# Ten select columns per quad in place of twelve in a fused graph-network kernel

**Trace summary.** How to read it: one execution, slowest core, us unless ns; L and a number is a source line. 1 busy time by engine, 2 the same in 40 slices (tenths; PEclk the granted TensorE clock), 3 DMA queues, 4 the chain that set the end, 5 groups by cost and what they waited for, 6 DMA issues and landing times. The chain is left out here.

```text
span 1956.8 us, 40899 instructions
## 1 busy us (share of the span) xinstructions
PE 1450.5 (74%) x10162; PEld 1312.0 (67%) x10162; DVE 1683.6 (86%) x6214; ACT 1309.9 (67%) x6322; POOL 1131.1 (58%) x1203
## 2 busy tenths in 40 slices
PE   1356888888887747688887788765058988888887
PEld 1245788878886636587777777655047877777776
DVE  5266899999999726589999999999358999999998
ACT  0379889999993137689898899855145565555551
POOL 3477777777730067777776665000377777777730
PEclk7568999999998958899999999989578999999999
DMA  2112333333321221134554444324424555555644
GB/s 56 33 54 80 86 103 103 108 103 103 107 78 45 71 66 54 54 96 118 140 143 134 135 132 126 98 76 135 137 59 135 157 154 156 156 156 156 161 130 124
DMA packets 302435, 211.16 MB, mean 108 GB/s; under 512 B 29449, under 2 KB 283208, under 8 KB 302168
## 3 DMA queue, kind: packets, MB, share of 16 engines
q1 hardware_dynamic: 264248, 130.25, 23.6%
q0 software_dynamic: 37920, 77.74, 14.8%
HBM read 130.62 MB, written 77.25 MB: 106 GB/s over the span
## 5 line engine op out<-in xcount | busy, mean ns | idle before, releaser
L1906 POOL DMA_INDIRECT ec_raw<-x,src_col x391 | 369.3, 944 | 298.3 <-issue 295.9
L1382 POOL DMA_INDIRECT eb_raw<-sums,src_col x391 | 375.2, 960 | 282.5 <-issue 251.7
L1382 POOL DMA_INDIRECT ea_raw<-in_x,src_col x391 | 370.4, 947 | 140.0 <-issue 132.9
L1433 PE MATMUL eb_sum_ps<-eb_ring,eb_select 128*128 x1672 | 244.6, 301 | 80.9 <-issue 55.1
L1433 PEld LDWEIGHTS eb_sum_ps<-eb_ring,eb_select 128*128 128x128 f32 x1672 | 219.5, 207 | 103.0 <-issue 99.1
L1945 PE MATMUL ec_sum_ps<-ec_ring,ec_select 128*128 x1672 | 234.8, 292 | 64.0 <-DVE ec_stage L2093 46.8
L1945 PEld LDWEIGHTS ec_sum_ps<-ec_ring,ec_select 128*128 128x128 f32 x1672 | 210.1, 198 | 104.0 <-issue 98.0
L1433 PE MATMUL ea_sum_ps<-ea_ring,ea_select 128*128 x1672 | 227.9, 289 | 31.4 <-issue 19.7
L1433 PEld LDWEIGHTS ea_sum_ps<-ea_ring,ea_select 128*128 128x128 f32 x1672 | 208.5, 200 | 45.8 <-issue 42.9
L1977 ACT ACTIVATE ec_turned<-ec_turn_ps 128x512 f32<-128x512 f32 x98 | 58.6, 598 | 206.2 <-PE ec_turn_ps L1922 206.2
L1930 PE MATMUL ec_prod_ps<-w_l,ec_turned 128*128 128x256 f32 x784 | 190.8, 387 | 0.0
(11 more groups left out here) (284 smaller groups left out, 3894.9 us busy)
## 6 DMA issues: line engine op xcount, KB each, us to landing
sums<-ea_stage SPq DMA_DIRECT2D x98, 256.0 KB
x<-eb_stage SPq DMA_DIRECT2D x98, 256.0 KB
ec_stage<-x SPq DMA_DIRECT2D x196, 128.0 KB
eb_x_in<-in_x SPq DMA_DIRECT2D x97, 256.0 KB
out<-ec_stage SPq DMA_DIRECT2D x97, 256.0 KB
ea_raw<-in_x,src_col POOLq DMA_INDIRECT x391
eb_raw<-sums,src_col POOLq DMA_INDIRECT x391
ec_raw<-x,src_col POOLq DMA_INDIRECT x391
```

What stands on the lines that cost most here:

```text
L1382: nc.gpsimd.indirect_dma_start(out=raw[:, at * D:(at + 1) * D], out_offset=None, in_=source, in_offset=bass.IndirectOffsetOnAxis(ap=c.src_ ...
L1433: return pe.matmul(sum_ps[n % 2][:, r * D:(r + 1) * D], select[n % 2][:, 3 * r + j, :], ring[:, bass.ds(where, D)], **flags)
L1906: nc.gpsimd.indirect_dma_start(out=raw[:, at * D:(at + 1) * D], out_offset=None, in_=x2, in_offset=bass.IndirectOffsetOnAxis(ap=c.src_col[ ...
```

**Starting point.**

| | before |
|---|---|
| time, median of 3 | 1958.43 us |
| profiled execution: its own time, span | 1958.62 us, 1956.8 us |
| DVE busy | 1683.6 us (86%) |
| PE busy | 1450.5 us (74%) |
| ACT busy | 1309.9 us (67%) |
| POOL busy | 1131.1 us (58%) |
| mean granted clock of TensorE | 0.906 |

**Reference program.**

```python
h = jnp.maximum(_layernorm(x, axis=-1), 0.0)
x = x + _L0_gnn_ref(h, edge_index, edge_weight, W1, b1, W2, b2)   # two of these inside:
#   h = hyp_linear(x, W, b)                    # mobius_matvec, proj, mobius_add
#   msg = w[:, None] * logmap0(h)[src]
#   agg = jax.ops.segment_sum(msg, dst, num_segments=n_nodes)
#   hyp_act(proj(expmap0(agg)))
h = jnp.maximum(_layernorm(x, axis=-1), 0.0)
# _L1_gnn_ref:
msg_in = (edge_attr_2[:, :, None] * h[src][:, None, :]).reshape(n_edges, 256)
x = x + jax.ops.segment_sum(msg_in @ W.T + b, dst, num_segments=n_nodes)
```

**Change tried.** Eight columns per quad stand for two edge tiles of each of its four node tiles, and two spare columns stand for whichever node tiles of the quad need a third. The tables pass ranks the flagged tiles of a quad, writes ten columns of relative destinations, and gives PE two ring slots and two column offsets. A quad with more than two flagged tiles sets `c.slow`.

```diff
-SLOTS = 4 * PAIRS + 1
+WILD = 2
+SLOTS = 2 * 4 + 1 + 2 * WILD
-        self.dst_in_tile = sb("dst_in_tile", [P, COLS, PAIRS], F32)
+        self.rel = sb("rel", [P, COLS // 4, 2 * 4 + WILD], F32)
 # tables pass, PE
+                pe.wait_ge(flagged, 1)
+                for b in range(BLK):
+                    last = pe.matmul(bank[0][:, b * P:(b + 1) * P], c.ones[:, :], flag_diag[:, b, :], start=True, stop=True)
+                last.then_inc(flags_ps, 1)
 # tables pass, DVE, before it waits for the gathered rows
+                link(v.tensor_tensor(flag_diag[:, :, :], under(c.ident[:, :], BLK), over(packed[:, :, PAIRS], P), ALU.mult))
+                dve.sem_inc(flagged, 1)
...
+                dve.wait_ge(flags_ps, 1)
+                v.memset(rank[:, :, 0], 0.0)
+                link(v.tensor_copy(flag_row[:, :, :], bank[0][:, :].rearrange("p (q r) -> p q r", r=4)))
+                v.tensor_copy(rank[:, :, 1], flag_row[:, :, 0])
+                link(v.tensor_tensor(rank[:, :, 2], flag_row[:, :, 0], flag_row[:, :, 1], ALU.add))
+                link(v.tensor_tensor(rank[:, :, 3], rank[:, :, 2], flag_row[:, :, 2], ALU.add))
+                link(v.tensor_tensor(crowd[:, :], rank[:, :, 3], flag_row[:, :, 3], ALU.add))
+                link(v.tensor_scalar(crowd[:, :], crowd[:, :], float(WILD), None, ALU.is_gt))
+                link(v.tensor_reduce(bad[:, 3:4], crowd[:, :], X, ALU.add))
+                for w in range(WILD):
+                    v.scalar_tensor_tensor(out=pick[:, w], in0=rank[:, :, :], scalar=float(w), in1=flag_row[:, :, :],
+                                           op0=ALU.is_equal, op1=ALU.mult)
 # tables pass, DVE, its last part
-                for j in range(PAIRS):
-                    v.tensor_copy(c.dst_in_tile[:, :, j], bank[1 + j][:, :])
+                for j in range(2):
+                    v.tensor_copy(c.rel[:, :, 0:8].rearrange("p q (r j) -> p q r j", j=2)[:, :, :, j],
+                                  bank[1 + j][:, :].rearrange("p (q r) -> p q r", r=4))
+                for w in range(WILD):
+                    last = v.tensor_tensor(third[:, w], bank[3][:, :].rearrange("p (q r) -> p q r", r=4), pick[:, w], ALU.mult)
+                link(last)
+                link(v.tensor_reduce(third_rel[:, :, :], third[:, :, :, :], X, ALU.add))
+                v.tensor_scalar(c.rel[:, :, 8:8 + WILD].rearrange("p q w -> p w q"), third_rel[:, :, :], -1.0, None, ALU.add)
...
-                v.tensor_copy(row[:, :, 9:13], by_quad[:, :, :, 2])
+                for w in range(WILD):
+                    v.tensor_tensor(third_row[:, w], by_quad[:, :, :, 2], pick[0:1, w], ALU.mult)
+                    last = v.tensor_tensor(third_row[:, WILD + w], under(columns[:, :], COLS // 4), pick[0:1, w], ALU.mult)
+                link(last)
+                link(v.tensor_reduce(third_slot[:, :, :], third_row[:, :, :, :], X, ALU.add))
+
+                link(v.tensor_reduce(unused[:, :, :], pick[0:1, :, :, :], X, ALU.add))
+                link(v.tensor_scalar(unused[:, :, :], unused[:, :, :], -1.0, 1.0, ALU.mult, ALU.add))
+                for w in range(WILD):
+                    last = v.tensor_tensor(unused[:, w], unused[:, w], by_quad[:, :, 0, 0], ALU.mult)
+                link(last)
+                link(v.tensor_tensor(third_slot[:, 0:WILD], third_slot[:, 0:WILD], unused[:, :, :], ALU.add))
+                v.tensor_copy(row[:, :, 9:9 + 2 * WILD].rearrange("p q w -> p w q"), third_slot[:, :, :])
 # both edge-pass functions
-    select = [sb(f"select{i}", [P, 4 * 3, P]) for i in range(2)]
+    select = [sb(f"select{i}", [P, 2 * 4 + WILD, P]) for i in range(2)]
-                thirds = load(c.slot_row[0:1, n:n + 1, 9:13])
-                for r in range(4):
-                    pair(r, 2, thirds[r], start=False, stop=False)
+                where = load(c.slot_row[0:1, n:n + 1, 9:9 + WILD])
+                column = load(c.slot_row[0:1, n:n + 1, 9 + WILD:9 + 2 * WILD], 3 * D)
+                for w in range(WILD):
+                    pe.matmul(sum_ps[n % 2][:, bass.ds(column[w], D)], select[n % 2][:, 8 + w, :],
+                              ring[:, bass.ds(where[w], D)], start=False, stop=False)
-            rel = c.dst_in_tile[:, 4 * n:4 * n + 4, :].rearrange("p t j -> p (t j)")
-            v.tensor_tensor(select[n % 2][:, :, :], under(lane_ps[:, :], 12), over(rel, P), ALU.is_equal).then_inc(selected, 1)
+            v.tensor_tensor(select[n % 2][:, :, :], under(lane_ps[:, :], 2 * 4 + WILD), over(c.rel[:, n, :], P),
+                            ALU.is_equal).then_inc(selected, 1)
```

More of the change, by code:

```diff
@@ L185, in tables_pass @@
         packed = sb("packed", [P, BLK, 4])
-        bad = sb("bad", [P, 3])
+        flag_diag = sb("flag_diag", [P, BLK, P])
+        flag_row = sb("flag_row", [P, COLS // 4, 4])
+        rank = sb("rank", [P, COLS // 4, 4])
+        crowd = sb("crowd", [P, COLS // 4])
+        pick = sb("pick", [P, WILD, COLS // 4, 4])
+        third = sb("third", [P, WILD, COLS // 4, 4])
+        third_rel = sb("third_rel", [P, WILD, COLS // 4])
+        third_row = sb("third_row", [1, 2 * WILD, COLS // 4, 4])
+        third_slot = sb("third_slot", [1, 2 * WILD, COLS // 4])
+        unused = sb("unused", [1, WILD, COLS // 4])
+        columns = sb("columns", [1, 4])
+        before0 = sb("before0", [P, BLK])
+        bad = sb("bad", [P, 4])
         next0, span, lead, live, wide, far, near = (
@@ L206, in tables_pass @@
         need_ready = sem("need_ready")
+        flagged = sem("flagged")
+        flags_ps = sem("flags_ps")
         rows_out = sem("rows_out")
@@ L273, in _ @@
                     g.iota(node0[:, j, :], pattern=[[P * P, BLK]], base=P * j, channel_multiplier=P, **small)
+                g.iota(columns[:, :], pattern=[[D, 4]], base=0, channel_multiplier=0, **small)
                 g.iota(tile_no[:, :], pattern=[[P, BLK]], base=0, channel_multiplier=1, **small)
@@ L362, in _ @@
                 v.tensor_scalar(packed[:, :, 0:PAIRS], lap[:, :, :].rearrange("p j b -> p b j"), float(D), None, ALU.mult)
+                v.tensor_scalar(before0[:, :], node0[:, 0, :], -1.0, None, ALU.add)
                 link(v.tensor_scalar(packed[:, :, PAIRS], span[:, :], float(PAIRS - 1), None, ALU.is_ge))
                 dve.sem_inc(slots_ready, 1)
+                link(v.tensor_tensor(flag_diag[:, :, :], under(c.ident[:, :], BLK), over(packed[:, :, PAIRS], P), ALU.mult))
+                dve.sem_inc(flagged, 1)
                 for i in range(2):
@@ L382, in _ @@
                 link(v.tensor_tensor(bad[:, 2:3], bad[:, 0:1], bad[:, 1:2], ALU.add))
+                dve.wait_ge(flags_ps, 1)
[10 more added lines that the diff above has]
+                                           op0=ALU.is_equal, op1=ALU.mult)
+                link(v.tensor_tensor(bad[:, 2:3], bad[:, 2:3], bad[:, 3:4], ALU.add))
                 dve.wait_ge(cols_ps, 1)
@@ L392, in _ @@
                 dve.wait_ge(gathered, 16 * PAIRS * BLK)
-                for j in range(PAIRS):
-                    last = v.tensor_tensor(needed[:, j], needed[:, j], over(node0[:, 0, :], P), ALU.subtract)
-                link(last)
+                for j in range(2):
+                    v.tensor_tensor(needed[:, j], needed[:, j], over(node0[:, 0, :], P), ALU.subtract)
+                link(v.tensor_tensor(needed[:, 2], needed[:, 2], over(before0[:, :], P), ALU.subtract))
                 dve.sem_inc(rel_ready, 1)
@@ L1387, in fast_pe, with load @@
     def fast_pe(pe):
-        def load(numbers):
+        def load(numbers, most=(4 * RING - 1) * D):
             return nc.values_load_multi_w_load_instructions(
-                numbers, engines=(mybir.EngineType.PE,), min_val=0, max_val=(4 * RING - 1) * D,
-                skip_runtime_bounds_check_because="the tables pass made the ring slots, each less its whole laps")[1]
+                numbers, engines=(mybir.EngineType.PE,), min_val=0, max_val=most,
+                skip_runtime_bounds_check_because="the tables pass made the slots, each less its whole laps")[1]
         def turn(q):
@@ L1432, in pair @@
             def pair(r, j, where, **flags):
-                return pe.matmul(sum_ps[n % 2][:, r * D:(r + 1) * D], select[n % 2][:, 3 * r + j, :],
+                return pe.matmul(sum_ps[n % 2][:, r * D:(r + 1) * D], select[n % 2][:, 2 * r + j, :],
                                  ring[:, bass.ds(where, D)], **flags)
```

**Effect.** The edit saved 1.7% of the run time.

The kernel after takes 1925.19 us (median of 4 runs, 1922.52 to 1925.32) against 1958.45 us of the kernel before (median of 4 runs): 33 us less, a ratio of 0.9826 with a 95% interval of 0.9814 to 0.9839. The profiled execution took 1922.52 us and spans 1920.8 us, 36.0 us less than that of before. TensorE's mean granted clock is 0.904 in it and 0.906 in that of before, so the gain does not come from the clock. The forecast was 1909 us, between 1893 and 1929.

A forecast was written before the change was run, and what follows sets the result against it. The prediction took DVE to bound most of each edge pass, with the gathers near in ec. From 1958 us it took 58 for shorter selects and added 9 for the tables pass: 1909 us, 8 in 10 between 1893 and 1929.

The forecast's parts named there:

- An element of the select costs 1.05 ns, so it gets 0.27 us shorter: DVE's select in each quad: 682 ns for 512 elements, 1754 for 1536, so 256 fewer elements save 0.27 us.
- DVE is full for 73 of ea's selects and stays slower than the gathers there, so these selects come through: Edge pass ea: DVE is 99 to 100% busy from about 250 us; about 73 shorter selects give 19.5 us.
- In eb, where GpSimd already waits, 84 selects give 22.5 us: Edge pass eb: DVE is full from 850 us, GpSimd makes 68 gathers in 100 us; 84 shorter selects give 22.5 us.
- In ec DVE just meets the gathers, so 16 us: Edge pass ec: gathers take 4.94 us a quad, DVE 5.2 falling to 4.93; 16 us counted of 22.7.
- The tables pass costs 9 us: Before the first gather: six operations of 512 elements, three reductions and some short ones, less two copies, add 9 us.
- TensorE's products change little: PE's products fall by little: 1672 matmuls are 98 quads of 8 in two passes, plus 13 quads with four thirds.
- the sum of 58 us less 9: Whole kernel: 58 us saved in the three edge passes, 9 us added by the tables pass, from 1958 to about 1909.
- The way to a slower time, a quad with three flagged tiles: Every pass would run the serial program, over 4300 us; held impossible at near 128 edges a tile; slower given 0.04.

**Why the prediction was right in its direction and too large in its gain.**

The main cause of the outcome is DVE's select, 0.27 us shorter in each of 98 quads of the three edge passes (ea, eb and ec). With the select alone widened back to twelve columns the kernel took 1965.8 us, 6.0 us more than the kernel before, where the change as a whole took 33.3 us off: the select is worth some 39 us. The tables pass takes 11.3 us back in front of the first gather, and all else together gave at most some 5 us. DVE's busy time in selects fell by 80 us, but the three passes became only 47 us shorter.

- *An element of the select costs 1.05 ns, so it gets 0.27 us shorter.* Right: 1481 ns after, 1754 before. The Trainium skill ("VectorE: DVE Perf Modes", The TRN2 errata) gives (N+151)/0.96 ns for an fp32 `tensor_tensor` add of N elements; an estimate for the select by it is 1491 and 1757 ns, within 1% of these rows.
- *DVE is full for 73 of ea's selects and stays slower than the gathers there, so these selects come through.* This is the step that failed most: forecast 19.5 us, measured 13.4. The prediction looked only at DVE and GpSimd. GpSimd's 391 gathers took 488 us in ea before and after alike, so DVE did not hold them up; what shrank was the time by which DVE was behind at the last gather, from 30.3 to 17.5 us. And ACT was busy for 190 of 200 us in the steady part of ea, and 194 after, level with DVE. With three gathers a quad in place of four on both kernels the change was still worth only 14.4 us in ea; with two of ACT's four row squares a quad also left out, 21.3 us. So two bounds lie close behind DVE in ea, the gathers and ACT. ACT was not relieved alone, so the share of each is open.
- *In eb, where GpSimd already waits, 84 selects give 22.5 us.* Measured 19.9, and 20.9 with three gathers a quad. The prediction counted DVE as full from 850 us on; it is 94% busy from 850 to 950 us and 99% only from 900 us on. That this is the missing 3 us was not tested.
- *In ec DVE just meets the gathers, so 16 us.* Right in kind, measured 14.0. The stream of 391 gathers lasts 487 us before and 488 after, 1.25 us a gather in place of the 1.235 reckoned. DVE's arrears at its end shrank from 16.3 to 4.6 us, which is 11.7 of the 14.0 us, and the work behind them by 2.7 us. With three gathers a quad the change was worth 27.5 us in ec, the whole of its 98 selects. With the select cut to eight columns ec gave only 3.1 us more, eb 18.4.
- *The tables pass costs 9 us.* Measured 11.3. The six operations of 512 elements and the three reductions are there as counted, but two of the operations took 1.05 us in place of 0.67. Of the two copies that were taken off, one is back in another form (a conversion of 0.61 us in place of one of 0.59), and the last part began 0.7 us later.
- *TensorE's products change little.* Right: 52 fewer instructions a pass (1672 before, 1568 and 52 after; each product shows as two), and at most some 5 us with all else.

So the sum of 58 us less 9 was 47 less 11 in the profiled executions, and 33 us by the medians. The way to a slower time, a quad with three flagged tiles, did not occur: all passes ran their fast program.

**What to carry to other kernels.**

Before a saving on the fullest engine is multiplied by its count, list for each stage what every other engine has left in that stage: in ea only half of the selects' saving came through, 13.4 of 26.8 us, beside an ACT that was 95% busy and a GpSimd at its full pace. A stream that never pauses has a fixed length, and then only the arrears behind its last item and the tail can be won; read them from the last start of the producer and the last start of its consumer. Set-up work that makes a steady operation cheaper is paid once but in full if it stands ahead of the first transfer, even on a single partition.

**What the runs showed of the hardware.**

GpSimd can be at its full pace of gathers while it shows 75.6% busy. Each gather of 128 rows of 512 bytes shows 0.94 us of work and 0.30 us ahead of it in which nothing is waited for, as here in the kernel after:

```profile
82.23 0.94 POOL L1438 DMA_INDIRECT ea_raw<-in_x,src_col  x1 [0.30 <-issue]
83.48 0.95 POOL L1438 DMA_INDIRECT ea_raw<-in_x,src_col  x1 [0.30 <-issue]
```

The Trainium skill ("Perfetto Trace Analysis", Identifying the Most-Contended Engine) takes the occupancy of Vector, Scalar and GpSimd as a fair measure of how near they are to their limit. For DVE, which reached 100.00 us busy in 100, the rows agree; for a GpSimd that issues indirect DMAs they do not, as in the windows where nothing holds it up it makes 80 or 81 gathers in 100 us at some 75.6%, and the measurement decides.

A reduction of DVE on one partition took as long as on all 128: 1024 elements to 256 took 1.21 us on one partition and 1.22 us on 128. And of two products of 512 elements on one partition, the one that reads every fourth element of its first operand took 1.05 us, the one whose first operand repeats four numbers 0.67 us; no run looked for the cause.
